# Gated output one state earlier, skip product ahead of the rows, every gather two states late, and a narrower wait for the split products, in an eight-core state-space and attention kernel

## The chip, the cores and the metric

One Trainium2 chip, eight cores. Every core runs the same program on its own copy of the data (each takes its own half of one batch element in the attention part through a small `half` input). The time is device microseconds of the slowest core. The engines are named as in the profile: PE is TensorE (PEld its weight loads), DVE is VectorE, ACT is ScalarE, POOL is GpSimd, SP issues the DMAs.

## The reference, cut to what matters

The first layer runs two stages of a selective state-space block over `x` of shape (4, 128, 64, 64), read as 4 sequences of 4096 tokens with 128 channels. Of one stage, with `E` = 256 inner channels and `N` = 16 states:

```python
xz = un @ W_in[i]                      # un: normed u
xm, z = xz[..., :E], xz[..., E:]
xm = silu(causal_depthwise_conv(xm) + conv_b[i])
dbl = xm @ W_xp[i]                     # rows: dt (8), B (16), C (16)
dt = softplus(dbl[..., :R] @ W_dt[i] + b_dt[i])
dA = exp(dt[..., None] * A)
dBx = dt[..., None] * Bm[:, :, None, :] * xm[..., None]
h = dA_t * h + dBx_t                   # scan over the tokens
y = einsum('ben,bn->be', h, C_t)
y = ys + Dp[i] * xm                    # skip product
y = y * silu(z)                        # gated output
out = u + y @ W_out[i]
```

Then come `out + residual`, an attention over 4096 tokens with scores of a squared distance, and a mixture of eight experts with the two best of each token. The change touches the first layer only.

## The kernel before, in words

**Tiles and stages.** The tokens are cut into tiles of 512 columns. Stage 0 has 32 tiles (four sequences of eight), stage 1 has 8 (one sequence). The 256 inner channels are two halves of 128 partitions. A tile goes through its 16 states one by one, and each engine has its own queue, written out by hand in a function `ssm` per engine, with semaphores between them. Work for tile t+1 (convolution's end, silu, rows, time step, gates) and t+2 (norm, first convolution taps) is put between the states of tile t at the places that the tables `PE_AT`, `ACT_AT`, `DVE_AT` and `POOL_AT` name, and so is the end of tile t-1 (gated output, output product, residual).

**One state n of tile t.**
- ScalarE writes the decay `exp(dt * A)` of both halves to a ring `work` of six slots, two states ahead (L641). For the nine states of `SPLIT` half 1's decay goes to the PSUM bank `psum_u[1]` instead (L647, `decay_in_bank`), as soon as both scans of the state before are done.
- DVE multiplies `dtx_banks` with the row of B for both halves (L784, `inputs`); in a split state only half 0, into `psum_u[0]` (L781), while POOL makes half 1's product two states ahead (L895, `split_input`). Then DVE scans half 0 and half 1 (L803; half 1 of a split state L799). Before its product DVE waits for `scan_done` of both halves of the state before.
- POOL multiplies the scanned state with the row of C (L905, `read_out`) into a ring `hc` of three slots. It waits for `scan_done` of both halves and, for the slot, for `sum_done` of the state three before.
- PE adds `hc` into the two banks of `psum_y` with an identity matrix (L449, `gather`): four recorded PE instructions a state. The banks start with the skip product `D_diag * xm` (L442, `skip`, four instructions), which must wait until the gated output of the tile before has been read from the same banks (`y_done`).

**Once a tile.** DVE: `silu` (L767) behind the states 1 and 2, `gated` (L811, two instructions of one half each) of tile t-1 behind the `silu` of state 2, waiting for `sum_done` of all 16 gathers of that tile; `residual` behind 6, `statistics` (stage 0) behind 7, `series` behind 9 and 12, `gate` (L758, makes `zs`) behind 11 and 14. PE: `centre` (L377) of t+2 at state 2, `dbl` (L412) of t+1 at 3, `var` at 4, `step` (L424) at 5 and 7, `finish` (L432) at 5, `gate` at 10 and 13, `conv` (L402) of t+2 in halves of two taps at 13, 14, 15 and at state 0 of the next tile; its second half waits for `zs` of t+1. ScalarE: the copy of `dbl`'s rows (L584) at 4, the time step's chain between 5 and 11. POOL: `ratio` at 7 and 9, waiting for ScalarE's inverse, `step` at 10 and 13, `step_x` (L246) of t+1 at state 14 ahead of that state's product. ScalarE copies the result of `step_x` into `dtx_banks` (L621, `place_dtx`) at the end of the tile, and DVE's first product of the next tile waits for that copy.

Of the kernel before, what the change touches and what calls it, by code (L numbers as in the profile page):

```python
# [26 lines left out]
OPEN = 1  # L27


SP_AT = dict(store_bc=6)  # L30
PE_AT = dict(centre=2, dbl=3, skip=3, var=4, step=(5, 7), finish=5, gate=(10, 13), conv=((13, 14), (15, 16)))
ACT_AT = dict(x_sigmoid=(0, 1), affine=14, rows=4, centred=3, rstd=4, soft_a=(5, 7), soft_e=(5, 8),
              soft_w=(6, 9), squares=(8, 11), z_sigmoid=(10, 13), normed=12, kept=3)
DVE_AT = dict(silu=(1, 2), gated=2, residual=6, series=(9, 12), gate=(11, 14), statistics=7)
POOL_AT = dict(ratio=(7, 9), scale_rows=5, step=(10, 13), step_x=14)
LATE = 2

# [8 lines left out]
def hybrid_kernel(nc, x, bn_gamma, bn_beta, ln_gamma, ln_beta, W_in, conv_w, conv_b, W_xp, W_dt, b_dt, A_log, Dp,  # L46
# [11 lines left out]
    HALVES = E // P  # L58
# [18 lines left out]
    with ExitStack() as ctx:  # L77
# [3 lines left out]
        def sem(name):  # L81
            return ctx.enter_context(nc.semaphore(name))
# [35 lines left out]
        S = {n: sem(n) for n in names}  # L118
# [4 lines left out]
        def tile(t):  # L123
            return chunk(t % NCH)
# [68 lines left out]
        def norm_bank(t):  # L193
            return psum_y[1] if t in SECOND else bank_a
# [10 lines left out]
        def bc_loaded(g):  # L205

            return S[f"bc_loaded{g % BC_SLOTS}"], OPEN + 16 * (g // BC_SLOTS + 1)

        def bc_row(g, m):

            return bc_ring[:, g // BC_GROUP % BC_SLOTS, m * BC_GROUP + g % BC_GROUP, :]
# [77 lines left out]
        with nc.Block() as block:  # L289
# [78 lines left out]
            def _(pe):  # L368
                mm = pe.matmul
                AT = PE_AT  # L370

                def centre(t, read):

                    pe.wait_ge(S["leaky_done"], OPEN + t + 1)
                    if t not in SECOND:
                        pe.wait_ge(S[read], OPEN + t)
                    mm(norm_bank(t)[:, :], centre_w[:, :], tile(t), start=True, stop=True).then_inc(S["centred"], 1)  # L377

                def var(t):

                    pe.wait_ge(S["squares_ready"], OPEN + t + 1)
                    mm(norm_bank(t)[:, :], mean_w[:, :], SQ[:, :], start=True, stop=True).then_inc(S["var_ready"], 1)
# [10 lines left out]
                def conv(t, h, taps):  # L393

                    if 0 in taps:
                        pe.wait_ge(S["normed_ready"], OPEN + t + 1)
                        if t in SECOND:
                            pe.wait_ge(S[f"xm_ready{h}"], OPEN + t)
                        else:
                            pe.wait_ge(S[f"zs_ready{h}"], OPEN + t)  # L400
                    for k in taps:
                        last = mm(prep[h][:, :], w_cv[:, k, h * P:(h + 1) * P], un[:, t % 2, k:k + CH],  # L402
                                  start=k == 0, stop=k == TAPS - 1)
                    if TAPS - 1 in taps:
                        last.then_inc(S[f"conv_ready{h}"], 1)

                def dbl(t):

                    for h in range(HALVES):
                        pe.wait_ge(S[f"xm_ready{h}"], OPEN + t + 1)  # L410
                    for h in range(HALVES):
                        last = mm(rows_bank(t)[0:ROWS, :], w_xp[:, h, :], xm[:, t % 2, h, :],  # L412
                                  start=h == 0, stop=h == HALVES - 1)
                    last.then_inc(S["dbl_ready"], 1)

                def step(t, h, residuals, normed):

                    pe.wait_ge(S["rows_ready"], OPEN + t + 1)
                    if t not in FIRST:
                        if h == 0:  # L420
                            pe.wait_ge(S["var_ln"], OPEN + normed)
                        else:
                            pe.wait_ge(S["resid_done"], OPEN + residuals)
                    mm(step_bank(t, h)[:, :], w_dt[DT_ROW:ROWS, h * P:(h + 1) * P], xp_rows[DT_ROW:ROWS, :],  # L424
                       start=True, stop=True).then_inc(S[f"step_ready{h}"], 1)

                def finish(t, rows):

                    pe.wait_ge(S["y_done"], OPEN + (t + 1) * HALVES)
                    pe.wait_ge(S["rows_ready"], OPEN + rows)  # L430
                    for h in range(HALVES):
                        last = mm(bank_b[:, :], w_out[:, h, :], yg[:, h, :], start=h == 0, stop=h == HALVES - 1)  # L432
                    last.then_inc(S["out_ready"], 1)

                def skip(t):

                    pe.wait_ge(S["y_done"], OPEN + t * HALVES)
                    if t in FIRST:
                        pe.wait_ge(S["rows_ready"], OPEN + t + 1)
                        pe.wait_ge(S["var_ln"], OPEN + t + 2)  # L440
                    for h in range(HALVES):
                        mm(psum_y[h][:, :], D_diag[:, h, :], xm[:, t % 2, h, :], start=True,  # L442
                           stop=False).then_inc(S["skip_done"], 1)

                def gather(t, n):

                    pe.wait_ge(S["hc_done"], OPEN + t * N + n + 1)
                    for h in range(HALVES):
                        last = mm(psum_y[h][:, :], ident[:, :], hc[:, (t * N + n) % HRING, h, :], start=False,  # L449
                                  stop=n == N - 1)  # L450
                    last.then_inc(S["sum_done"], 1)

                def ssm(s, q):
                    t = T0[s] + q
                    mid, norm = q + 1 < COUNT[s], q + 2 < COUNT[s]
                    normed = t + 2 + norm
                    for k in range(N):
                        if q and mid and k + N == AT["conv"][1][1]:
                            conv(t + 1, 1, HALF_TAPS[1])
                        if norm and k == AT["centre"]:  # L460
                            centre(t + 2, "xm_ready0")
                        if mid and k == AT["dbl"]:
                            dbl(t + 1)
                        if norm and k == AT["var"]:
                            var(t + 2)
                        if mid and k in AT["step"]:
                            step(t + 1, AT["step"].index(k), t, normed)
                        if q and k == AT["finish"]:
                            finish(t - 1, t + 1 + mid)
                        if mid and k in AT["gate"]:  # L470
                            gate(t + 1, AT["gate"].index(k))
                        for h in range(HALVES):
                            if norm and k in AT["conv"][h]:
                                conv(t + 2, h, HALF_TAPS[AT["conv"][h].index(k)])
                        if k == AT["skip"]:
                            skip(t)
                        if q and k < LATE:
                            gather(t - 1, N + k - LATE)
                        if AT["skip"] <= k <= 2 * AT["skip"]:
                            gather(t, k - AT["skip"])  # L480
                        if k >= 2 * AT["skip"]:
                            gather(t, k - LATE)

                for s in range(STAGES):
                    t0 = T0[s]
# [256 lines left out]
            def _(dve):  # L742
                AT = DVE_AT

# [25 lines left out]
                def inputs(t, n):  # L770

                    g = t * N + n
                    if n % BC_GROUP == 0:
                        dve.wait_ge(*bc_loaded(g // BC_GROUP))
                    if n == 0:
                        dve.wait_ge(S["dtx_placed"], OPEN + t + 1)
                        for h in range(HALVES):
                            dve.wait_ge(S[f"zs_ready{h}"], OPEN + t + 1)
                    dve.wait_ge(S["scan_done"], OPEN + g * HALVES)
                    if n in SPLIT:  # L780
                        dve.tensor_tensor(psum_u[0][:, :], psum_dtx[0][:, :], bc_row(g, 0), ALU.mult).then_inc(S["inputs_done"], 1)  # L781
                        return
                    row = bc_row(g, 0).rearrange("p (o c) -> p o c", o=1).to_broadcast([P, HALVES, CH])
                    dve.tensor_tensor(u_banks[:, :, :], dtx_banks[:, :, :], row, ALU.mult).then_inc(S["inputs_done"], 1)  # L784

# [744 lines left out]
```

## Time and profile before

| | |
|---|---|
| median of 3 runs | 3119.67 us (3113.55 to 3187.41) |
| profiled execution, its own time | 3107.14 us |
| span of the slowest core in the profile | 3105.0 us (the eight cores: 3098.4 to 3105.0) |
| mean granted clock of TensorE | 0.919 to 0.921 of full speed |
| busy share of DVE, PE, POOL, ACT | 87%, 79%, 73%, 62% |

How to read it: one execution on the slowest core was profiled, and all times in the rows are of that execution, in microseconds from the start of its span. Busy shares are means over stages with different limits. PEclk is the clock that the chip granted to TensorE in a stretch, 1.00 being 2.4 GHz and 0.50 being 1.2 GHz. A number in square brackets behind a row is the idle time of the engine just before it, with the instruction that ended it.

### The profile page before, as it was taken

How to read it: one execution, taken by the hardware profiler on the slowest of the kernel's cores; microseconds unless marked ns; L12 is line 12 of the kernel's file. 1: busy time of each engine (PE TensorE's matmuls, PEld its weight loads, DVE VectorE, ACT ScalarE, POOL GpSimd, SP SyncE). 2: the span in 40 equal slices, each digit the busy share in tenths (PEclk: the TensorE clock that was granted, in tenths of full speed). 3: DMA queues.
4: the chain of work that ended last, by engine and by line, in shares of the span. 5: the costliest groups of instructions: out<-in, count | busy, mean ns of one | idle time of the engine just before them, and what ended most of it. 6: DMA issues, size and time to landing. Idle time of an engine off the chain costs nothing. (4 is left out here: it accounts for less than half of the span.)

```text
span 3105.0 us, 23638 instructions; the slowest of 8 cores (3098.4 to 3105.0 us)
## 1 busy us (share of the span) xinstructions
PE 2438.0 (79%) x5089; PEld 930.7 (30%) x5089; DVE 2714.9 (87%) x2874; ACT 1933.9 (62%) x3342; POOL 2268.2 (73%) x1248
## 2 busy tenths in 40 slices
PE   2778777787787877878778787775788787699999
PEld 1223232232232322323223232222233232244432
DVE  4899999999999999999999999997699999947765
ACT  3666666666666666666666666652766666356651
POOL 0778888888888888888888888886488888810000
PEclk9889999899998999989999899988889899999999
DMA  5665766656666566665666656663576666500000
GB/s 153 154 140 136 162 145 146 143 136 158 146 145 147 136 156 146 146 149 136 153 145 149 149 136 149 149 149 80 133 178 145 146 136 160 111 8 0 0 1 14
DMA packets 84223, 393.39 MB, mean 127 GB/s; under 512 B 18520, under 2 KB 21232, under 8 KB 42480
## 3 DMA queue, kind: packets, MB, share of 16 engines
q1 hardware_dynamic: 84080, 391.89, 55.3%
q14 instruction: 102, 0.84, 0.1%
q8 instruction: 41, 0.67, 0.1%
HBM read 348.87 MB, written 42.99 MB: 126 GB/s over the span
## 5 line engine op out<-in xcount | busy, mean ns | idle before, releaser
L905 POOL TENSOR_TENSOR hc<-work,bc_ring 128x1024 f32<-128x1024 f32 x640 | 1507.0, 2361 | 343.0 <-PE y_banks L449 259.6
L449 PE MATMUL y_banks<-hc,ident 128*128 128x512 f32 x2560 | 1222.8, 609 | 310.3 <-POOL hc L905 310.3
L803 DVE TENSOR_TENSOR_SCAN work<-work,kept,u_banks 128x512 f32<-128x512 f32 x805 | 1003.9, 1273 | 19.8
L449 PEld LDWEIGHTS y_banks<-hc,ident 128*128 128x128 f32 x2560 | 466.9, 191 | 1016.0 <-POOL hc L905 517.8
L641 ACT ACTIVATE work<-dt_s,A_s 128x512 f32<-128x512 f32 x920 | 627.9, 708 | 42.7 <-POOL dt_s L237 41.0
L647 ACT ACTIVATE u_banks<-dt_s,A_s 128x512 f32<-128x512 f32 x360 | 246.9, 686 | 391.8 <-DVE work L803 255.0
L895 POOL TENSOR_TENSOR up<-dtx,bc_ring 128x512 f32<-128x512 f32 x360 | 459.3, 1276 | 0.0
L784 DVE TENSOR_TENSOR u_banks<-dtx_banks,bc_ring 128x1024 f32<-128x1024 f32 x280 | 344.8, 1232 | 96.6 <-ACT dtx_banks L621 83.9
L799 DVE TENSOR_TENSOR_SCAN work<-u_banks,kept,up 128x512 f32<-128x512 f32 x315 | 397.2, 1261 | 26.2 <-ACT u_banks L647 26.2
L402 PE MATMUL prep_banks<-un,w_cv 128*128 128x512 f32 x640 | 312.7, 615 | 20.4 <-ACT un L548 20.4
L781 DVE TENSOR_TENSOR u_banks<-dtx_banks,bc_ring 128x512 f32<-128x512 f32 x360 | 249.7, 694 | 7.1
L412 PE MATMUL prep_banks<-xm,w_xp 128*40 128x512 f32 x152 | 137.0, 1057 | 104.4 <-DVE xm L767 104.4
L402 PEld LDWEIGHTS prep_banks<-un,w_cv 128*128 128x128 f32 x640 | 127.9, 201 | 192.2 <-issue 177.1
L377 PE MATMUL prep_banks<-X,centre_w 128*128 128x512 f32 x76 | 67.2, 981 | 136.4 <-DVE xm L767 92.9
L1296 ACT ACTIVATE e<-t0s,nk 128x512 f32<-128x512 f32 x128 | 91.9, 721 | 96.5 <-DVE t0s L1356 95.5
L803 DVE TENSOR_TENSOR_SCAN work<-work,cols,u_banks 128x512 f32<-128x512 f32 x115 | 143.4, 1272 | 2.8
L226 POOL TENSOR_TENSOR ln<-ln 128x512 f32<-128x512 f32 x38 | 48.4, 1272 | 120.2 <-ACT ln L542 120.2
L442 PE MATMUL y_banks<-xm,D_diag 128*128 128x512 f32 x160 | 121.1, 901 | 11.8 <-DVE yg L811 11.8
L390 PE MATMUL prep_banks<-un,w_z 128*128 128x512 f32 x152 | 91.0, 683 | 42.3 <-DVE sp_s L752 42.3
L555 ACT ACTIVATE sp_a<-prep_banks 128x512 f32<-128x512 f32 x76 | 45.4, 597 | 118.6 <-PE prep_banks L390 118.6
L559 ACT ACTIVATE sp_a<-sp_a,cols 128x512 f32<-128x512 f32 x160 | 115.5, 722 | 5.2
L590 ACT ACTIVATE sp_a<-prep_banks,evec 128x512 f32<-128x512 f32 x76 | 52.2, 687 | 89.6 <-PE prep_banks L424 89.6
(224 smaller groups left out, 2847.6 us busy)
## 6 DMA issues: line engine op xcount, KB each, us to landing
bc_ring<-bc_rows_dram SPq DMA_DIRECT2D x320, 1024.0 KB, 8.6
bc_rows_dram<-xp_rows SPq DMA_DIRECT2D x40, 1024.0 KB, 13.4
X<-in_x_dram SPq DMA_DIRECT2D x5, 2048.0 KB, 16.8
work<-in_L_conv_conv_w_dram SPq DMA_DIRECT2D x2, 512.0 KB
out_dram<-X SPq DMA_DIRECT2D x4, 256.0 KB, 2.1
ew<-in_L_ffn_expert_w_dram SPq DMA_DIRECT2D x1, 512.0 KB
work<-in_L_conv_W_in_dram SPq DMA_DIRECT2D x2, 128.0 KB
w_z<-in_L_conv_W_in_dram SPq DMA_DIRECT2D x2, 128.0 KB
```

The costliest lines, as they stand in the source:

```text
L402: last = mm(prep[h][:, :], w_cv[:, k, h * P:(h + 1) * P], un[:, t % 2, k:k + CH], start=k == 0, stop=k == TAPS - 1)
L412: last = mm(rows_bank(t)[0:ROWS, :], w_xp[:, h, :], xm[:, t % 2, h, :], start=h == 0, stop=h == HALVES - 1)
L442: mm(psum_y[h][:, :], D_diag[:, h, :], xm[:, t % 2, h, :], start=True, stop=False).then_inc(S["skip_done"], 1)
L449: last = mm(psum_y[h][:, :], ident[:, :], hc[:, (t * N + n) % HRING, h, :], start=False, stop=n == N - 1)
L641: go(work[:, g % WRING, h, :], dt_s[:, t % 2, h, :], ACT.Exp, scale=A_s[:, stage_of(t) * HALVES + h, n:n + 1]).then_inc(S["decay_ready"], 1)
L647: go(psum_u[1][:, :], dt_s[:, t % 2, 1, :], ACT.Exp, scale=A_s[:, stage_of(t) * HALVES + 1, n:n + 1]).then_inc(S["decay_banked"], 1)
L781: dve.tensor_tensor(psum_u[0][:, :], psum_dtx[0][:, :], bc_row(g, 0), ALU.mult).then_inc(S["inputs_done"], 1)
L784: dve.tensor_tensor(u_banks[:, :, :], dtx_banks[:, :, :], row, ALU.mult).then_inc(S["inputs_done"], 1)
L799: dve.tensor_tensor_scan(slot, psum_u[1][:, :], up[:, i % UP_SLOTS, :], first, ALU.mult, ALU.add).then_inc(S["scan_done"], 1)
L803: dve.tensor_tensor_scan(slot, slot, psum_u[h][:, :], first, ALU.mult, ALU.add).then_inc(S["scan_done"], 1)
L895: TT(up[:, i % UP_SLOTS, :], dtx[:, 1, :], bc_row(g, 0), ALU.mult).then_inc(S["up_done"], 1)
L905: TT(hc[:, g % HRING, :, :], work[:, g % WRING, :, :], bc_row(g, 1).rearrange("p (o c) -> p o c", o=1).to_broadcast([P, HALVES, CH]), ALU. ...
```

## The change

`PE_AT["skip"]` goes from 3 to 2 and `skip(t)` stands ahead of `dbl(t + 1)` in PE's queue (behind `centre(t + 2)`). The gathers are issued two states late throughout: gather n at state n+2, where before gathers 0 to 3 were issued at the states 3 to 6 and from state 6 on two states late (two gathers at state 6). `DVE_AT["gated"]` goes from 2 to 1: the gated output of tile t-1 stands behind state 1 and its `silu`, ahead of state 2. And DVE's product of a split state waits for the scan of half 0 of the state before, no longer for that of half 1 as well.

```diff
-PE_AT = dict(centre=2, dbl=3, skip=3, var=4, step=(5, 7), ...)
+PE_AT = dict(centre=2, skip=2, dbl=3, var=4, step=(5, 7), ...)
-DVE_AT = dict(silu=(1, 2), gated=2, residual=6, ...)
+DVE_AT = dict(silu=(1, 2), gated=1, residual=6, ...)
@@ PE, ssm
                             centre(t + 2, "xm_ready0")
+                        if k == AT["skip"]:
+                            skip(t)
                         if mid and k == AT["dbl"]:
                             dbl(t + 1)
...
-                        if k == AT["skip"]:
-                            skip(t)
-                        if q and k < LATE:
+                        if k >= LATE:
+                            gather(t, k - LATE)
+                        elif q:
                             gather(t - 1, N + k - LATE)
-                        if AT["skip"] <= k <= 2 * AT["skip"]:
-                            gather(t, k - AT["skip"])
-                        if k >= 2 * AT["skip"]:
-                            gather(t, k - LATE)
@@ DVE, inputs
-                    dve.wait_ge(S["scan_done"], OPEN + g * HALVES)
                     if n in SPLIT:
+                        dve.wait_ge(S["scan_done"], OPEN + (g - 1) * HALVES + 1)
                         dve.tensor_tensor(psum_u[0][:, :], psum_dtx[0][:, :], bc_row(g, 0), ALU.mult)...
                         return
+                    dve.wait_ge(S["scan_done"], OPEN + g * HALVES)
```

## Rows read from the trace of the kernel before

**Rows 1.** The page: busy time of each engine.

```profile
PE 2438.0 (79%) x5089; PEld 930.7 (30%) x5089; DVE 2714.9 (87%) x2874; ACT 1933.9 (62%) x3342; POOL 2268.2 (73%) x1248
```

**Rows 2.** Busy time by stretch: one tile, then stretches for the granted clock (PEclk).

```profile
core 0: us, PE busy (x) PEld busy (x) DVE busy (x) ACT busy (x) POOL busy (x), PEclk, DMA share, GB/s
989.40:1054.25 64.85, 51.38 (x106) 19.18 (x105) 60.91 (x60) 43.19 (x76) 56.74 (x32) 0.92 0.64 146
998.00:1007.00 9.00, 6.78 (x8) 1.56 (x8) 8.79 (x11) 4.03 (x8) 4.95 (x3) 0.50 0.73 164
1008.00:1021.00 13.00, 13.00 (x31) 5.22 (x30) 12.76 (x13) 8.31 (x16) 10.47 (x6) 1.00 0.38 81
1026.00:1041.00 15.00, 7.58 (x16) 2.90 (x17) 14.76 (x17) 12.15 (x23) 15.00 (x10) 1.00 0.93 232
2189.00:2205.00 16.00, 7.01 (x9) 2.38 (x9) 7.15 (x10) 14.94 (x25) 1.26 (x1) 0.50 0.81 182
```

**Rows 3.** Waits, whole run: us in total, times, longest us.

```profile
POOL hc L905 <- PE y_banks L449: 259.6, 42, 6.8
...
DVE u_banks L784 <- ACT dtx_banks L621: 83.9, 40, 3.1
...
DVE work L799 <- ACT u_banks L647: 30.3, 39, 1.1
```

**Rows 4.** Timeline, first half of the tile that starts at 989.40 (start, us, engine, line).

```profile
988.22 4.68 POOL L905 TENSOR_TENSOR hc<-work,bc_ring 128x1024 f32<-128x1024 f32 x2
...
989.40 1.23 DVE L784 TENSOR_TENSOR u_banks<-dtx_banks,bc_ring 128x1024 f32<-128x1024 f32 x1 [1.74 <-ACT dtx_banks L621]
...
992.96 1.98 PE L449 MATMUL y_banks<-hc,ident 128*128 128x512 f32 x4 [0.34 <-POOL hc L905]
...
996.79 0.72 DVE L767 SCALAR_TENSOR_TENSOR xm<-prep_banks,evec,sg 128x512 f32<-128x512 f32 x1
...
997.66 2.05 PE L377 MATMUL prep_banks<-X,centre_w 128*128 128x512 f32 x2 [2.72 <-DVE xm L767]
...
1001.70 1.27 DVE L811 TENSOR_TENSOR yg<-zs,y_banks 128x512 f32<-128x512 f32 x2
...
1001.93 3.61 PE L412 MATMUL prep_banks<-xm,w_xp 128*40 128x512 f32 x4 [2.22 <-DVE xm L767]
...
1004.82 1.26 DVE L799 TENSOR_TENSOR_SCAN work<-u_banks,kept,up 128x512 f32<-128x512 f32 x1
...
1005.47 3.00 PE L442 MATMUL y_banks<-xm,D_diag 128*128 128x512 f32 x4
...
1006.18 0.70 DVE L781 TENSOR_TENSOR u_banks<-dtx_banks,bc_ring 128x512 f32<-128x512 f32 x1
```

**Rows 5.** Timeline, the same tile from the first gather on.

```profile
1007.96 0.56 ACT L584 COPY xp_rows<-prep_banks 40x512 f32<-40x512 f32 x1
1008.11 1.26 DVE L799 TENSOR_TENSOR_SCAN work<-u_banks,kept,up 128x512 f32<-128x512 f32 x1
...
1010.26 2.36 POOL L905 TENSOR_TENSOR hc<-work,bc_ring 128x1024 f32<-128x1024 f32 x1 [6.59 <-PE y_banks L449]
...
1012.89 2.35 POOL L905 TENSOR_TENSOR hc<-work,bc_ring 128x1024 f32<-128x1024 f32 x1 [0.27 <-issue]
...
1015.56 5.31 PE L449 MATMUL y_banks<-hc,ident 128*128 128x512 f32 x12
...
1021.96 0.69 ACT L590 ACTIVATE sp_a<-prep_banks,evec 128x512 f32<-128x512 f32 x1 [1.52 <-PE prep_banks L424]
...
1023.90 1.28 DVE L799 TENSOR_TENSOR_SCAN work<-u_banks,kept,up 128x512 f32<-128x512 f32 x1 [0.77 <-ACT u_banks L647]
```

**Rows 6.** Timeline, end of that tile and start of the next.

```profile
1048.40 0.66 DVE L758 TENSOR_TENSOR zs<-sg,prep_banks 128x512 f32<-128x512 f32 x1
...
1050.76 2.36 POOL L246 TENSOR_TENSOR dtx<-dt_s,xm 128x1024 f32<-128x1024 f32 x1
...
1053.15 1.02 ACT L621 COPY dtx_banks<-dtx 128x1024 f32<-128x1024 f32 x1 [2.50 <-POOL dtx L246]
...
1054.26 1.23 DVE L784 TENSOR_TENSOR u_banks<-dtx_banks,bc_ring 128x1024 f32<-128x1024 f32 x1 [2.09 <-ACT dtx_banks L621]
```

More of the change, by code:

```diff
@@ L30 @@
 SP_AT = dict(store_bc=6)
-PE_AT = dict(centre=2, dbl=3, skip=3, var=4, step=(5, 7), finish=5, gate=(10, 13), conv=((13, 14), (15, 16)))
+PE_AT = dict(centre=2, skip=2, dbl=3, var=4, step=(5, 7), finish=5, gate=(10, 13), conv=((13, 14), (15, 16)))
 ACT_AT = dict(x_sigmoid=(0, 1), affine=14, rows=4, centred=3, rstd=4, soft_a=(5, 7), soft_e=(5, 8),
               soft_w=(6, 9), squares=(8, 11), z_sigmoid=(10, 13), normed=12, kept=3)
-DVE_AT = dict(silu=(1, 2), gated=2, residual=6, series=(9, 12), gate=(11, 14), statistics=7)
+DVE_AT = dict(silu=(1, 2), gated=1, residual=6, series=(9, 12), gate=(11, 14), statistics=7)
 POOL_AT = dict(ratio=(7, 9), scale_rows=5, step=(10, 13), step_x=14)
```

## Prediction

> **What bounds the kernel now.** I read the views from coarse to fine. The page comes first: DVE is busy for 87% of the span, POOL for 73%, averages over the tile loop and the attention and expert part behind it [rows 1]. So the loop has to be read by itself. The busy time of one tile shows two full engines: a period of 64.85 us, in which DVE works 60.91 and POOL 56.74 [rows 2]. I call the start of a tile T (here 989.40) and name its 16 states 0 to 15. DVE idles or drains for 3.94 us of a tile, POOL for 8.11.
>
> The waits of the whole run say where. POOL waits 259.6 us for `y_banks` of PE, about once a tile, 6.5 us each; DVE waits 83.9 us at the start of the 40 tiles for the copy into `dtx_banks`, and 30.3 us for a decay in a bank [rows 3]. The timeline links these into one loop. At 996.79 `silu` 0 runs, then state 2, `silu` 1, and `gated` at 1001.70. Only then does PE start `dbl` (L412), behind it `skip` (L442) at 1005.47, behind that the first gather [rows 4]. `hc` has three slots, so the product of state 3 waits for gather 0 and begins at 1010.26 after 6.59 us of idleness, though its scan ended at 1006.08 [rows 4, 5]. From state 4's product at 1012.89 POOL has no hole left (15.00 busy of 15 between 1026 and 1041 [rows 2]) until `step_x` ends at 1050.76 + 2.36 = 1053.12. The copy ends at 1054.17, and DVE, which was finished at 1054.26 - 2.09 = 1052.17, starts the next tile [rows 6]. So the period is set by the loop DVE (silu 1) -> PE (dbl, skip, gather 0) -> POOL's unbroken queue -> ScalarE copy -> DVE. DVE is only 3 us behind it as a bound.
>
> **The change part by part.**
>
> *Earlier gated output, skip and first gathers.* Nothing is computed more or less; no DMA moves in SP's queue, and on POOL nothing moves. On DVE `gated` (two products, 1.27 us) changes places with state 2's product and scans and `silu` 1, so DVE's sum stays. It can run behind `silu` 0, at 996.79 + 0.64 = 997.43, that is T + 8.0. It waits for gather 15 of the tile before, which ended at 992.96 + 1.98 = 994.94, T + 5.5 [rows 4]: 2.5 us of room. Queued behind that wait on DVE are state 2 and `silu` 1; PE's `skip` waits for it too. `silu` 1 comes 1.27 us later, at about 1002.3, and `dbl` waits for its end at 1003.0.
>
> PE's new order in state 2 is `centre`, `skip`, gather 0, then `dbl`, gather 1, `var`, gather 2. The old rows give two paces: `dbl`, four matmuls from 1001.93 to 1005.47, about 0.85 us each, under a granted clock of 0.50 (1.2 GHz); and 12 gather matmuls in 5.31 us, 0.43 each, at 1.00 (2.4 GHz) [rows 2, 4, 5]. `centre` starts at 997.66 and takes two slow matmuls, to 999.4; `gated` is done at 998.7. `skip` at the slow pace ends at 1002.8, gather 0 at 1006.2 slow or 1004.5 fast. State 3's scan ends at 1006.08, so POOL's product starts near 1006.2 instead of 1010.26: the 6.6 us wait is gone, and 4.1 of it is time, the rest was waiting for the scan anyway.
>
> What is late next is state 4. Its scan ends at 1009.37 [rows 5], so its product cannot start before about 1009.45: 3.4 us earlier than 1012.89. It also needs gather 1. With the full clock back by 1005, `dbl` and gather 1 end by 1008 and the 3.4 holds. If the low clock lasts to 1007.5 as now, gather 0 ends at 1006.2, `dbl` at 1008.8, gather 1 at 1010.5, the product starts at 1010.7, and 2.2 is left. From there POOL's queue is the same unbroken one, so `dtx_banks` is ready 3.4 or 2.2 us earlier.
>
> *What else this moves.* `dbl` ends at 1007 to 1008.8 instead of 1005.5; ScalarE only came to copy its rows at 1007.96 [rows 5], so this costs 0 to 0.9 there. In exchange PE has no hole between `centre` and `dbl` (2.22 idle before [rows 4]), so `finish`, the gathers up to 4 and `step` 1 come up to 2.5 us earlier. The 1.52 us that ScalarE waits for `step` 1 goes, and with it DVE's 0.77 us wait for the decay of state 8 [rows 5]. With the overlap of about 0.08 us that unhindered DVE instructions show (1.27 us for two products of 0.68), that is worth 0.85 a tile on DVE.
>
> *The split wait.* Now the split product waits for both scans of the state before, the second of which ran just ahead of it in the same queue. The row before the product of state 4 ends at 1006.08 and the product begins at 1006.18: 0.10 us of gap against an overlap of 0.08 elsewhere [rows 4]. Waiting for the scan before that one, long done, gives back 0.18. Of the nine split states only 4 and 11 have a scan directly ahead of the product; ahead of 3, 7, 8, 10, 12, 13 and 15 stands a silu, a residual, the statistics, a series or a gate, which already covers the wait. State 11's gap should be smaller, since an odd state has one wait less to clear (no `bc_loaded`); I take 0.11 there, between nothing and 0.18. Sum 0.29 a tile, if DVE is the bound; its cover for the decay of half 1 is the first scan, about as long as the second (1.26 us), as before. The Trainium skill (VectorE: DVE Perf Modes, The DRAIN you can't avoid) speaks against this edit: a semaphore after each DVE operation costs nothing over one at the end. By it the 0.29 is zero and the total about 11 us less; the 0.10 us gap of the row disagrees, so I keep the 0.29.
>
> **The sum.** DVE's own end of tile becomes 1052.17 - 0.85 - 0.29 = 1051.03, and with a gap of 0.10 the next tile starts at 1051.13, 3.13 us earlier. POOL's loop would allow 1054.26 - 3.4 = 1050.86 at the full clock and 1052.06 with the low stretch where it is. So the period is 61.7 (DVE is the bound) or 62.65 (the loop still is). I take 62.0, 2.85 less, nearer the first, because PE's sparse stretch ahead of `centre` shrinks. It occurs in 38 of the 40 tiles; the last one of each stage has no `step_x`, and gets only the 0.3. 38 x 2.85 + 1 = 109 us. The profiled execution took 3107.14 us (span 3105.0), so 2998. The median of the three runs shown is 3119.67, 0.4% above it: 2998 x 1.004 = 3010, and as two of the three runs lie at 3113.55 and 3119.67 I say **3008**. The two ends are 38 x 3.13 + 1 = 120, which is 2999 on the median's scale, and 38 x 2.2 + 1 = 85, which is 3034. Stage 1 has no statistics, 0.67 us less DVE work in seven tiles, which can take off another 4. Below that nothing is left on DVE to win. The forecast's own range is 2985 to 3035.
>
> **The rivals.**
>
> *A part comes back through ScalarE.* `dbl` stands behind `skip` and gather 0, so rows, time step and the second inverse come late, while POOL now wants its ratio 1 two to three us sooner. For it: ScalarE's 0.9 us above, and a margin between inverse and ratio that is only about 1.7 us now. Against it: `step` 1 comes earlier by more. It would leave 1.2 to 2.0 us a tile of the gain: 46 to 76 us, 3043 to 3073.
>
> *The clock falls over the last gathers.* The last five blocks of four PE instructions (two halves of `conv` with gathers 13, 14, 15) follow the gate product `zs`, which ended at 1049.06 [rows 6], 3.2 us ahead of the new T. At 0.43 they need 8.6 us and end at T + 5.4, 2.6 ahead of `gated`. The low stretch of 9 us at half clock [rows 2] stands behind T + 8 today; ahead of it PE was idle for 2.72 us and worked for 1.98 [rows 4]. If it came ahead of T + 8 instead, 4.5 us would be lost and `gated` would hold DVE 1.9 us; the period is 63.6, the gain 1.25 x 38 = 48 us, and with a POOL loop that also gets late somewhat less: 3072 to 3095. A rule of the Trainium skill bears on it (Perfetto Trace Analysis, Matmul Optimizations): matmuls should come back to back in batches, since the engine scales with its use, and this change breaks up a batch of 12 gather matmuls. Against it: between 1026 and 1041 PE was busy for only 7.58 of 15 us and the clock stayed at 1.00 [rows 2].
>
> *Slower.* The same mechanism, whole: all five blocks at the half clock. They take 17.2 us and end at T + 14.0, 6.0 late; DVE stands at the new wait in state 1 with state 2, `silu` 1 and so `dbl` behind it. The period is 61.7 + 6.0 = 67.7, 38 x 2.9 = 110 us more: 3230. It decides from the point where the last gathers end later than T + 8.0 + 3.1. Such a long stretch exists between the stages (16 us at 0.50), where PE worked 7.01 of 16 [rows 2], but in no tile's middle.
>
> *It does not do what it says*, since `gated` might be held by gather 15 anyway: excluded as far as 2.5 us of room go.
>
> **How the numbers follow.** Chances: forecast 0.73, part back through ScalarE 0.12, clock over the last gathers 0.08, slower 0.04, and 0.03 for no change for a reason I don't see. The range for 8 in 10 takes the forecast and the nearer half of the first rival: 2982 to 3050. A measurement of this kernel tells 2% (62 us) from no change, so faster means below 3057: forecast, most of the first rival: 0.83. Within 2%: 0.13. Slower: 0.04.
>
> **What the next profile would show.** Right: `gated` (L811) stands between `silu` 0 and state 2 without idle time; POOL's wait for `y_banks` falls from 259.6 to under 40; DVE's wait for `dtx_banks` from 83.9 to under 30; tiles start every 61.7 to 62.6 us; the gap ahead of the product of state 4 goes from +0.10 to an overlap. Wrong: idle time of DVE ahead of L811, a POOL wait for ScalarE's inverse ahead of the ratio, or a granted clock of 0.50 in the last 3 us of a tile.

## The result, and the profile after

The changed kernel is faster: the ratio to the kernel before is 0.9626, 95% interval 0.9597 to 0.9656. On the scale of the median shown before (3119.67 us) that is 3003 us; 3008 was forecast. Its own median of six runs is 3031.91 us, because in three of the six the cores of one die ran at a lower TensorE clock; these are left out of the ratio and of all that follows. The profiled execution took 2988.92 us against 3107.14, 118 less; 109 was forecast, between 85 and 120.

The page of the profile after (span, busy time, granted clock in tenths over 40 slices):

```profile
span 2986.8 us, 23638 instructions; the slowest of 8 cores (2977.6 to 2986.8 us)
...
PE 2437.7 (82%) x5089; PEld 952.4 (32%) x5089; DVE 2699.8 (90%) x2874; ACT 1932.0 (65%) x3342; POOL 2269.3 (76%) x1248
...
PEclk9877999999999989999999999998778999999999
```

DVE is busy for 90% of the span, where it was 87% [rows 1]: the same work in a shorter time. One tile of the changed kernel, a stretch from T + 7.9 to T + 11.4 of the tile behind it, and a stretch ahead of an early tile (columns: length, busy time and instructions of each engine, granted clock, DMA):

```profile
core 6: us, PE busy (x) PEld busy (x) DVE busy (x) ACT busy (x) POOL busy (x), PEclk, DMA share, GB/s
1009.16:1070.86 61.70, 51.64 (x105) 20.20 (x104) 60.62 (x61) 43.11 (x76) 56.73 (x32) 0.92 0.68 154
1078.80:1082.30 3.50, 3.18 (x4) 1.47 (x5) 3.46 (x5) 0.00 (x0) 3.25 (x2) 0.51 0.60 131
252.80:259.60 6.80, 6.11 (x8) 2.02 (x7) 6.63 (x7) 3.89 (x8) 6.80 (x4) 0.50 0.51 117
```

The tile is 61.70 us long where it was 64.85 [rows 2]; DVE works 60.62 of it, POOL 56.73. The low clock from about T + 8 to T + 18 [rows 2] has become a stretch of 3.5 us in some tiles and is absent there in others; over the span TensorE was at the low clock for 331 to 347 us by core, where it was 492 to 506. From tile 4 on every tile of stage 0 starts 61.65 to 61.71 us after the last (one of 62.0), and those of stage 1 settle at 61.3. The waits of the whole run that answer to [rows 3] (us in total, times, longest):

```profile
POOL hc L904 <- DVE work L802: 106.6, 85, 9.0
...
POOL hc L904 <- DVE work L798: 85.8, 83, 1.4
...
POOL hc L904 <- PE y_banks L449: 27.3, 18, 1.9
...
DVE yg L810 <- PE y_banks L449: 17.3, 7, 4.6
...
DVE u_banks L783 <- ACT dtx_banks L619: 7.3, 9, 1.6
```

POOL's wait for `y_banks` fell from 259.6 to 27.3 us, DVE's wait for the copy into `dtx_banks` from 83.9 to 7.3, and its wait for the decay of state 8 (30.3) is down to a single 0.5. POOL waits for DVE's scans instead, 192.4 us in all (70.6 before): it has caught up with DVE. The timeline of the tile that starts at T = 1009.16, against [rows 4, 5]:

```profile
1009.16 1.23 DVE L783 TENSOR_TENSOR u_banks<-dtx_banks,bc_ring 128x1024 f32<-128x1024 f32 x1
...
1011.46 3.60 PE L449 MATMUL y_banks<-hc,ident 128*128 128x512 f32 x8
...
1016.55 0.73 DVE L765 SCALAR_TENSOR_TENSOR xm<-prep_banks,evec,sg 128x512 f32<-128x512 f32 x1
...
1017.19 1.28 DVE L810 TENSOR_TENSOR yg<-zs,y_banks 128x512 f32<-128x512 f32 x2
...
1019.26 2.64 PE L442 MATMUL y_banks<-xm,D_diag 128*128 128x512 f32 x4
...
1021.74 1.88 PE L449 MATMUL y_banks<-hc,ident 128*128 128x512 f32 x4
...
1023.55 1.91 PE L412 MATMUL prep_banks<-xm,w_xp 128*40 128x512 f32 x4
...
1024.58 1.26 DVE L798 TENSOR_TENSOR_SCAN work<-u_banks,kept,up 128x512 f32<-128x512 f32 x1
...
1025.75 0.67 DVE L779 TENSOR_TENSOR u_banks<-dtx_banks,bc_ring 128x512 f32<-128x512 f32 x1
...
1025.98 2.36 POOL L904 TENSOR_TENSOR hc<-work,bc_ring 128x1024 f32<-128x1024 f32 x1 [1.36 <-DVE work L798]
...
1027.66 1.26 DVE L798 TENSOR_TENSOR_SCAN work<-u_banks,kept,up 128x512 f32<-128x512 f32 x1
...
1029.09 2.35 POOL L904 TENSOR_TENSOR hc<-work,bc_ring 128x1024 f32<-128x1024 f32 x1 [0.75 <-DVE work L798]
```

Gather 15 of the tile before ends at T + 5.9, `gated` stands behind `silu` 0 at T + 8.03 with no idle time, `skip` at T + 10.1, gather 0 at T + 12.6, and only then `dbl`. State 3's product starts at T + 16.82 (it was T + 20.86), right behind its scan, and state 4's at T + 19.93 (it was T + 23.49), also right behind its scan. Gather 0 ended at T + 14.5 and gather 1 at T + 18.2, each before the product that needs it could start anyway. The product of state 4 on DVE (L779) starts 0.09 us before the scan ahead of it ends, at 1025.84: the gap of +0.10 has become an overlap. At the tile's end the copy and the next tile's first product, against [rows 6]:

```profile
1069.35 1.02 ACT L619 COPY dtx_banks<-dtx 128x1024 f32<-128x1024 f32 x1 [0.23 <-POOL dtx L246]
...
1070.86 1.23 DVE L783 TENSOR_TENSOR u_banks<-dtx_banks,bc_ring 128x1024 f32<-128x1024 f32 x1
```

DVE starts 0.49 us behind the end of the copy; it was 0.09 before, after an idle time of 2.09. The bound has changed hands from the loop through POOL to DVE's own queue. The 3.2 us of a tile are 1.95 of the wait at its start (2.08 to 0.13, medians over the tiles), 0.85 at state 8 and 0.29 at the states 4 and 11; what is left, 0.1, stands in no one place.

### The profile page after: what moved, and what is told of

The parts are those of the page before. It is cut to its first block and busy times, and to the rows that moved or that the text cites. A ratio compares the mean times of both kernels' runs of the same rounds, so it can differ in the third digit from the quotient of the medians.

```text
span 2986.8 us, 23638 instructions; the slowest of 8 cores (2977.6 to 2986.8 us)
## 1 busy us (share of the span) xinstructions
PE 2437.7 (82%) x5089; PEld 952.4 (32%) x5089; DVE 2699.8 (90%) x2874; ACT 1932.0 (65%) x3342; POOL 2269.3 (76%) x1248
## 5 line engine op out<-in xcount | busy, mean ns | idle before, releaser
L449 PE MATMUL y_banks<-hc,ident 128*128 128x512 f32 x2560 | 1285.6, 638 | 137.0 <-POOL hc L904 136.9
L449 PEld LDWEIGHTS y_banks<-hc,ident 128*128 128x128 f32 x2560 | 506.4, 204 | 886.1 <-issue 603.5
L402 PE MATMUL prep_banks<-un,w_cv 128*128 128x512 f32 x640 | 318.7, 625 | 20.9 <-ACT un L546 20.9
L390 PE MATMUL prep_banks<-un,w_z 128*128 128x512 f32 x152 | 108.9, 806 | 182.3 <-DVE sp_s L750 182.3
L779 DVE TENSOR_TENSOR u_banks<-dtx_banks,bc_ring 128x512 f32<-128x512 f32 x360 | 246.7, 685 | 0.0
L377 PE MATMUL prep_banks<-X,centre_w 128*128 128x512 f32 x76 | 52.4, 779 | 115.0 <-DVE xm L765 71.8
L442 PE MATMUL y_banks<-xm,D_diag 128*128 128x512 f32 x160 | 110.9, 832 | 15.1 <-DVE yg L810 15.0
L424 PE MATMUL prep_banks<-xp_rows,w_dt 8*128 8x512 f32 x152 | 87.4, 655 | 31.5 <-DVE X L815 31.5
L390 PEld LDWEIGHTS prep_banks<-un,w_z 128*128 128x128 f32 x152 | 27.2, 223 | 249.7 <-DVE sp_s L750 248.6
```

The lines of the kernel that those rows point to most:

```text
L390: mm(gate_bank(t, h)[:, :], w_z[:, h * P:(h + 1) * P], un[:, t % 2, HIST:HIST + CH], start=True, stop=True).then_inc(S[f"z_ready{h}"], 1)
```

## The experiments

Here "period" is the median distance of tile starts in stage 0 of the profiled execution, on a core whose clock is one of the higher of the eight; T is the start of a tile. Ratios are to the kernel before.

**e1: without the narrower wait.**

```diff
 # DVE inputs, changed kernel
-                    if n in SPLIT:
-                        dve.wait_ge(S["scan_done"], OPEN + (g - 1) * HALVES + 1)
+                    dve.wait_ge(S["scan_done"], OPEN + g * HALVES)
+                    if n in SPLIT:
```

> The changed kernel with the old wait of the split products (both scans of the state before). Theory (DVE is the bound now): the gaps ahead of the products of states 4 and 11 come back, 0.29 us a tile, the period is 61.67 + 0.29 = 61.96, and a profiled execution takes 2989 + 12 = 3001 us. Rival 1 (the narrower wait was a main part of the gain): above 3030. Rival 2 (a rule of the Trainium skill, VectorE: DVE Perf Modes, The DRAIN you can't avoid: a semaphore costs nothing): period unchanged at 61.67.

Period 62.02, ratio 0.9727 (0.9688 to 0.9766). The profiled execution took 3006.7 us, 6 more than forecast, since more of the tiles waited at the gated output. The narrower wait is worth 0.35 us a tile, about a tenth of the 3.2, and 18 us of the 118 between the profiled executions. Both rivals fall. With the old wait the products of the states 4 and 11 start 0.10 and 0.04 us behind the end of the scan ahead (medians), without it 0.08 before that end.

**e2: the narrower wait alone.**

```diff
 # DVE inputs, kernel before
+                    if n in SPLIT:
+                        dve.wait_ge(S["scan_done"], OPEN + (g - 1) * HALVES + 1)
-                    dve.wait_ge(S["scan_done"], OPEN + g * HALVES)
-                    if n in SPLIT:
```

> The kernel before with the narrower wait of the split products alone. Theory (the loop over PE's skip and POOL's queue sets the period before, DVE does not): the two gaps close, but the 0.29 us goes into DVE's wait at the start of a tile, which grows from 2.1 to 2.4; period 64.85, time unchanged at 3107 within 3. Rival (DVE sets the period before): 0.29 x 40 = 12 us less.

Period 64.84, ratio 0.9993 (0.9954 to 1.0032). DVE's gap at the start of a tile grew from 2.08 to 2.24 and the one at state 8 from 0.77 to 0.94: what the edit saves turns into waiting. Before, DVE was not the bound, and the rival falls.

**e3: the gated output alone.**

```diff
-DVE_AT = dict(silu=(1, 2), gated=2, ...)
+DVE_AT = dict(silu=(1, 2), gated=1, ...)
```

> The kernel before with the gated output behind state 1 instead of state 2, and nothing else: PE still has dbl, skip, gather 0 in this order. Theory (loop): silu 1 and so dbl, skip and gather 0 come 1.27 us later, POOL's queue and the start of the next tile too; period 64.85 + 1.3 = 66.1, 3107 + 48 = 3155 us. Rival (POOL's wait for gather 0 is spare time): only the order of DVE changes, 3107.

A miss: 3155 us was expected. The period is 64.85, and the spans of the four cores with the higher clocks are 3101.6 to 3104.5 us, as before; there is no ratio for this kernel. PE and POOL in the tile that starts at 989.48:

```profile
1003.21 3.42 PE L412 MATMUL prep_banks<-xm,w_xp 128*40 128x512 f32 x4 [4.37 <-DVE xm L767]
...
1006.56 1.98 PE L442 MATMUL y_banks<-xm,D_diag 128*128 128x512 f32 x4
...
1008.38 1.88 PE L449 MATMUL y_banks<-hc,ident 128*128 128x512 f32 x4
...
1010.34 2.35 POOL L905 TENSOR_TENSOR hc<-work,bc_ring 128x1024 f32<-128x1024 f32 x1 [5.39 <-PE y_banks L449]
```

`dbl` did start 1.2 us later (T + 13.73, was T + 12.53). But `skip` took 1.8 us to the first gather and not 2.8 [rows 4], because the low clock had ended when it ran, and POOL's product of state 3 starts at T + 20.86, exactly as before. So the start of `dbl` does not set that time alone; the clock under `dbl` and `skip` does too. The rival's number came true, but not its reason: e12 shows that POOL's wait for gather 0 is not spare time.

**e4: the kernel before with `step_x` ahead of the product of state 13.**

```diff
-POOL_AT = dict(..., step_x=14)
+POOL_AT = dict(..., step_x=13)
```

> The kernel before with POOL's step_x ahead of the product of state 13 instead of state 14, nothing else. Theory (the loop ends in POOL's unbroken queue up to step_x): dtx_banks is ready 2.35 us earlier, DVE's wait of about 2.0 at the start of a tile goes, and DVE's own sum with the gap at state 8 left in is the next bound: period 64.85 - 1.99 = 62.9, 3107 - 76 = 3031 us, although POOL still waits 6 us a tile for gather 0. Rival (POOL's wait for gather 0 itself is what costs): that wait is still there, period 64.85, 3107 us.

Period 62.03, spans of the four cores with the higher clocks 3003 to 3006 us. The ratio, 0.9832 (0.9522 to 1.0141), is too wide to tell anything; the reading rests on the period and on these spans. The waits of core 0, against [rows 3]:

```profile
POOL hc L905 <- PE y_banks L449: 206.8, 67, 6.3
...
DVE work L799 <- ACT u_banks L647: 7.4, 8, 1.3
...
DVE u_banks L784 <- ACT dtx_banks L621: 5.1, 4, 1.6
```

POOL still waits 206.8 us for `y_banks`. The rival falls: that wait cost time only through the queue that follows it. The gain is 0.9 us a tile more than expected: the product of state 4 also starts 1.1 us earlier (T + 22.40), and DVE's wait at state 8 falls from 30.3 us in the run to 7.4, while the mean clock of PE in a tile rose from 0.92 to 0.94.

**e5: the changed kernel with the gated output back behind state 2.**

```diff
-DVE_AT = dict(silu=(1, 2), gated=1, ...)
+DVE_AT = dict(silu=(1, 2), gated=2, ...)
```

> The changed kernel with the gated output back behind the silu of state 2; skip stays ahead of dbl. Theory: skip now waits for a gated output that ends 13.6 us into the tile, and dbl stands behind skip and gather 0; the product of state 3 starts about as late as in the kernel before, that of state 4 (it needs gather 1, behind dbl) up to 1 us later; period 64.0 to 65.5, near 3105 us: moving skip and the gathers without the gated output gives nothing. Rival (the order of skip and dbl on PE alone is what gave the gain): 62, 2990 us.

Period 64.86, ratio 0.9961 (0.9944 to 0.9979; 3096 us). The tile that starts at 984.99:

```profile
984.99 1.23 DVE L783 TENSOR_TENSOR u_banks<-dtx_banks,bc_ring 128x1024 f32<-128x1024 f32 x1 [0.70 <-ACT dtx_banks L619]
...
998.62 3.78 PE L442 MATMUL y_banks<-xm,D_diag 128*128 128x512 f32 x4 [3.32 <-DVE yg L810]
...
1002.19 2.36 PE L449 MATMUL y_banks<-hc,ident 128*128 128x512 f32 x4
...
1004.48 1.91 PE L412 MATMUL prep_banks<-xm,w_xp 128*40 128x512 f32 x4
...
1008.45 2.37 POOL L904 TENSOR_TENSOR hc<-work,bc_ring 128x1024 f32<-128x1024 f32 x1 [1.46 <-PE y_banks L449]
```

`skip` waits for the gated output until T + 13.6, `dbl` stands behind it at T + 19.5, gathers 1 behind that, and state 4's product starts at T + 23.46, where it stood in the kernel before (T + 23.49). The rival falls: the order on PE alone gives nothing in a settled tile, and with e3 the two moves need each other. The 12 us that the ratio shows lie mainly in the first tile of each stage, which takes 60.1 us where it took 65.0 and 64.8.

**e6: more work for PE, in the kernel before.** The centring product is written three times into the same bank; the result is the same.

```diff
 # PE centre
+                    for _ in range(2 if t not in SECOND else 0):
+                        mm(norm_bank(t)[:, :], centre_w[:, :], tile(t), start=True, stop=True)
                     mm(norm_bank(t)[:, :], centre_w[:, :], tile(t), start=True, stop=True)...
```

> The kernel before with the centring product of each tile written three times into the same bank (same result), which fills PE's idle time ahead of dbl with four more PE instructions. Clock theory (before, the wait for gather 0 is as long as it is because dbl and skip run at 1.2 GHz in a low stretch of 10.2 us that follows PE's idle time): the low stretch gets shorter than 7 us, gather 0 ends up to 2.3 us earlier, the period falls from 64.85 to about 62.9, 3031 us, with more work on PE. Rival (clock follows something else): the added slow products delay dbl by up to 0.9 us, the period is 64.85 to 65.8, 3107 to 3145 us.

Ratio 0.9699 (0.968 to 0.9718), period 62.14: with four more PE instructions in each tile and nothing else, most of the gain of the change is there. The tile that starts at 1016.74, then its stretch from `centre` to gather 0:

```profile
core 0: us, PE busy (x) PEld busy (x) DVE busy (x) ACT busy (x) POOL busy (x), PEclk, DMA share, GB/s
1016.74:1078.88 62.14, 50.84 (x110) 19.88 (x109) 60.80 (x60) 43.41 (x76) 56.78 (x32) 0.97 0.66 153
1025.00:1034.80 9.80, 8.35 (x19) 3.22 (x20) 9.59 (x11) 4.50 (x9) 5.32 (x3) 1.00 0.60 134
```

```profile
1029.27 1.88 PE L414 MATMUL prep_banks<-xm,w_xp 128*40 128x512 f32 x4 [1.45 <-DVE xm L769]
...
1031.08 1.98 PE L444 MATMUL y_banks<-xm,D_diag 128*128 128x512 f32 x4
...
1032.90 1.88 PE L451 MATMUL y_banks<-hc,ident 128*128 128x512 f32 x4
...
1034.86 2.35 POOL L907 TENSOR_TENSOR hc<-work,bc_ring 128x1024 f32<-128x1024 f32 x1 [3.84 <-PE y_banks L451]
```

The granted clock is 1.00 where it was 0.50 [rows 2]. `dbl` starts at T + 12.53 as before, but `dbl` and `skip` take 1.8 us each (3.5 and 2.8 before), and POOL's product of state 3 starts at T + 18.1 instead of T + 20.86. The period falls by 2.7 where 2.0 was expected.

**e12: e3 and e6 together.**

```diff
-DVE_AT = dict(silu=(1, 2), gated=2, ...)
+DVE_AT = dict(silu=(1, 2), gated=1, ...)
 # and the repeated centring product of e6
```

> The gated output alone moved ahead of state 2, as in e3_gated_only, and the centring product written three times, as in e6_before_centre3. Clock theory (in e3 the 1.27 us by which dbl started later was swallowed because the low clock ended before skip ran, so skip took 1.8 instead of 2.8 us; with the clock high in both, nothing swallows it): period 62.2 + 1.3 = 63.5, 3010 + 48 = 3058 us. Rival (dbl's start does not matter for the loop): 62.2, 3010 us, as with the repeated product alone.

Period 64.94, ratio 0.9999 (0.9988 to 1.0011). Both forecasts miss. The rival falls: against e6 the later `dbl` costs 2.8 us a tile. But that is more than the 1.27 of the sum, because the clock did not stay high. The tile that starts at 992.24, with the stretch of `dbl`:

```profile
core 1: us, PE busy (x) PEld busy (x) DVE busy (x) ACT busy (x) POOL busy (x), PEclk, DMA share, GB/s
992.24:1057.14 64.90, 52.12 (x109) 20.00 (x108) 60.90 (x60) 43.09 (x76) 56.77 (x32) 0.95 0.63 146
1005.80:1009.20 3.40, 3.23 (x4) 0.58 (x4) 3.26 (x5) 2.81 (x7) 1.90 (x1) 0.51 0.70 157
```

```profile
1005.97 3.44 PE L414 MATMUL prep_banks<-xm,w_xp 128*40 128x512 f32 x4 [2.65 <-DVE xm L769]
...
1009.34 1.99 PE L444 MATMUL y_banks<-xm,D_diag 128*128 128x512 f32 x4
...
1011.16 1.88 PE L451 MATMUL y_banks<-hc,ident 128*128 128x512 f32 x4
...
1013.12 2.36 POOL L907 TENSOR_TENSOR hc<-work,bc_ring 128x1024 f32<-128x1024 f32 x1 [5.42 <-PE y_banks L451]
```

The clock fell to 0.51 just while `dbl` ran, behind PE's idle time of 2.65 us, and `dbl` took 3.4 us instead of 1.8. 1.2 us of later start and 1.6 us of slow clock make the 2.8. The clock is low for 357 to 373 us of the span here (by core), for 316 to 333 in e6 and for 492 to 506 in the kernel before, whose period is within 0.1 us of e12's: which matmuls it covers counts more than how long it lasts.

**e7: the changed kernel with state 14 split as well.**

```diff
-SPLIT = (3, 4, 7, 8, 10, 11, 12, 13, 15)
+SPLIT = (3, 4, 7, 8, 10, 11, 12, 13, 14, 15)
```

> The changed kernel with state 14 a split state as well: DVE's product shrinks from 1.23 to 0.69 us and loses the 0.10 us gap, 0.72 us less a tile; POOL gets one more product of 1.28 us between state 4 and step_x. Theory (POOL's unbroken queue from state 4 to step_x stands only 0.4 us behind DVE as a bound): the period is 61.3 + 1.3 = 62.6, 2989 + 35 = 3024 us, and DVE waits about 1.5 us for dtx_banks again. Rival (DVE is the only bound, POOL has 5 us to spare): period 60.95, 2961 us.

Period 62.51 (62.50 to 62.53 on all eight cores), profiled execution 3014.38 us, ratio 0.9767 (0.9656 to 0.9879). Less work for DVE made a tile 0.85 us longer than in the changed kernel, though the ratios' intervals touch: POOL's queue from state 4 to the copy grew by 1.2 us, one product, and now stands behind DVE's sum. The copy and DVE's start, with DVE's wait back:

```profile
1079.94 1.02 ACT L619 COPY dtx_banks<-dtx 128x1024 f32<-128x1024 f32 x1 [2.17 <-POOL dtx L246]
...
1081.05 1.23 DVE L783 TENSOR_TENSOR u_banks<-dtx_banks,bc_ring 128x1024 f32<-128x1024 f32 x1 [1.67 <-ACT dtx_banks L619]
```

**e8: state 14 split, and `step_x` ahead of the product of state 13.**

```diff
-SPLIT = (3, 4, 7, 8, 10, 11, 12, 13, 15)
+SPLIT = (3, 4, 7, 8, 10, 11, 12, 13, 14, 15)
-POOL_AT = dict(..., step_x=14)
+POOL_AT = dict(..., step_x=13)
```

> The kernel with state 14 split, and step_x ahead of the product of state 13 instead of 14, which takes 2.36 us out of POOL's queue ahead of step_x. Theory: DVE's saving of 0.72 us counts in full, as POOL (58.0 + 1.3 = 59.3 us of work) follows; period 60.95, 2989 - 27 = 2962 us, faster than both kernels. Rival (POOL's total or a late gather 15 holds DVE at the gated output): period 61.7 or more, 2989 us.

Ratio 0.952 (0.9503 to 0.9536), median 2958.8 us, period 60.95: the fastest of all, by 5% over the kernel before and by about 1% over the changed one. One tile:

```profile
core 0: us, PE busy (x) PEld busy (x) DVE busy (x) ACT busy (x) POOL busy (x), PEclk, DMA share, GB/s
994.30:1055.21 60.91, 50.85 (x104) 19.45 (x104) 59.93 (x60) 43.40 (x77) 57.93 (x33) 0.94 0.67 155
```

DVE works 59.93 us of the tile and POOL 57.93, one instruction more than in [rows 2].

**e9: the changed kernel with `step_x` earlier.**

```diff
-POOL_AT = dict(..., step_x=14)
+POOL_AT = dict(..., step_x=13)
```

> The changed kernel with step_x ahead of the product of state 13 instead of 14, nothing else. Theory: in stage 0 DVE alone is the bound, so the period stays at 61.67; in stage 1, where DVE has no statistics, POOL's queue is the bound at 61.28 and gives way to DVE's sum, near 60.95; 7 x 0.33 = 2 us less, and a little from the two stretches of three tiles at the start of each stage; 2984 to 2989 us. Rival (the copy into dtx_banks still costs 0.1 to 1.4 us in stage 0): 61.5, 2980 us.

Period 61.67 in stage 0, 61.08 in stage 1 (61.28 before this edit); profiled execution 2988.89 us. As expected in stage 0: `step_x` ends 2.1 us earlier (T - 3.67 where it was T - 1.55), the copy into `dtx_banks` only 0.33 earlier (T - 0.83, was T - 0.50), as it also waits for DVE's last product and stands behind a decay in ScalarE's queue, and nothing follows, since DVE is the bound. In stage 1 the gain is 0.2 where 0.33 was expected.

**e10: states 6 and 14 split.**

```diff
-SPLIT = (3, 4, 7, 8, 10, 11, 12, 13, 15)
+SPLIT = (3, 4, 6, 7, 8, 10, 11, 12, 13, 14, 15)
-POOL_AT = dict(..., step_x=14)
+POOL_AT = dict(..., step_x=13)
```

> States 6 and 14 split as well, step_x ahead of the product of state 13. DVE's sum falls to 61.67 - 1.44 = 60.23. POOL's queue from state 4's scan to the copy was 61.3 with neither, 62.5 with one more product, 60.2 with one more and step_x earlier; two more make 61.4. Theory (the longer of the two is the period): 61.4, slower than with state 14 alone (60.95): 2955 + 17 = 2972 us. Rival (DVE alone counts): 60.2, 2927 us.

On core 2, at the high clock, the period is 61.26 and the span 2970.8, close to the theory (61.4, 2972). The product of state 4 starts 0.8 us later there (T + 20.75), because POOL's extra product for state 6 stands just ahead of it. As a time the forecast is missed: the profiled execution took 3008.52 us, because on core 6, the slowest, the last gathers came late and DVE waited for them at the gated output in most tiles, 1.84 us at the median (0.29 on core 2); its tiles take 60.8 to 63.8 us, 62.9 at the median.

**e11: e8 with the centring product written twice.**

```diff
 # PE centre, kernel of e8
+                    if t not in SECOND:
+                        mm(norm_bank(t)[:, :], centre_w[:, :], tile(t), start=True, stop=True)
```

> State 14 split, step_x ahead of state 13's product, and the centring product written twice (same result), which gives PE two more instructions where it used to idle ahead of skip. Without it some tiles take 61.5 to 63.0 instead of 60.95 because gather 15 is late and DVE waits at the gated output. Clock theory: the low stretches get fewer or shorter and these tiles vanish, 10 tiles x 0.6 = 6 us less, near 2949 us. Rival (the low clock follows what PE does elsewhere in a tile, or the added product only delays skip): 2955 us or up to 10 more.

No gain: the two cores with the highest clock took 2955.2 and 2951.7 us, in the range of e8 (2949.9 to 2956.7), with period 60.95 and still some tiles of 61.5. The profiled execution took 2991.47 us, set by four cores with mean clocks of 0.903 to 0.910; it ran on another chip than e8, whose cores had 0.945 to 0.947, so what the second product does on such cores stays open. On the cores that can be compared, more PE work at this place does nothing for the gathers at the end of a tile.

**One number ties the runs.** Start of state 4's product on POOL against the period (medians over the tiles of stage 0):

| kernel | product of state 4 | period | difference |
|---|---|---|---|
| before | T + 23.49 | 64.85 | 41.4 |
| e2, e3, e5 | T + 23.48, 23.48, 23.46 | 64.84, 64.85, 64.86 | 41.4 |
| e12 | T + 23.60 | 64.94 | 41.3 |
| e6 | T + 20.76 | 62.14 | 41.4 |
| e7 (one more product on POOL) | T + 19.93 | 62.51 | 42.6 |
| after (DVE's sum 61.67 is longer) | T + 19.92 | 61.65 | 41.7 |
| e1 (DVE's sum is longer) | T + 20.14 | 62.02 | 41.9 |
| e10, core 2 (two more products, one of them ahead of state 4's; `step_x` earlier) | T + 20.75 | 61.26 | 40.5 |
| e4, e8 (`step_x` earlier; DVE's sum is longer) | T + 22.40, 19.93 | 62.03, 60.93 | 39.6, 41.0 |

The period is the longer of two numbers: 41.4 us behind the start of state 4's product (POOL's unbroken queue and the copy; 1.2 more for a further product in it, about 2.4 less with `step_x` one product earlier), and DVE's own sum. The table by itself shows no cause, as both numbers of a row come from one trace. The cause is shown by e6, which changes only what comes before that start, and by e4 and e7, which change what follows it.

## Why the prediction was right, point by point

- **The loop over POOL's queue as the bound.** Right, and shown by e2, e4, e6 and e7: the period follows the start of state 4's product plus 41.4 us.
- **What starts the loop.** Here a step failed, without harm to the sum. The prediction wrote "the period is set by the loop DVE (silu 1) -> PE (dbl, skip, gather 0)". By that, 1.27 us later for `silu` 1 should be 1.27 us a tile. e3 gave nothing and, at the higher clock, e12 2.8. PE's link from `dbl` to gather 0 is 3.6 or 6.4 us long, by the clock, and e6 gains 2.7 us a tile by the clock alone, in the old order. So it is not shown that the new order gains by its order: it takes gather 0 out from behind `dbl`, but 2.7 of the 3.2 could be had in the old order by keeping the clock up. Without the narrower wait the new order has a period of 62.02 (e1), the old one at the high clock 62.14 (e6). What the new order does is to make the loop less dependent on the clock: the changed kernel's tiles with and without the short low stretch behind T + 8 are equally long within 0.1 us, as the product of state 3 waits for its scan in both. The gathers were not moved two states late by themselves; what that part is worth stays open.
- **The size.** State 3's product was put at 1006.2, T + 16.8, and measured at T + 16.82; state 4's at T + 20.05, measured T + 19.93. Both bounds of the period were worked out (61.7 and 62.65) and the 62.0 between them was taken; the lower was right, 61.65 to 61.71. That the choice leant towards it had a reason, PE's sparse stretch that shrinks, and the low clock did get shorter; the 62.0 itself was a guess between two bounds. It explains 38 x 0.3 = 11 us of the difference; the tiles that waited at the gated output gave some of it back.
- **State 8's wait and the split wait.** The first went as forecast. The second was put at 0.29 us a tile, and e1 measures 0.35; alone (e2) it is worth nothing, as the condition "if DVE is the bound" had it. The 0.11 taken for state 11 was measured as 0.12. The Trainium skill (VectorE: DVE Perf Modes, The DRAIN you can't avoid) reports that eight copies with a semaphore after each take as long as with one after the last. The prediction and e1 read this as a rule for a wait as well; for a wait on the instruction just ahead it does not hold here, as the gap of state 4's product shows, +0.10 with the wait and -0.08 us without it (medians), and the measurement decides.
- **The part back through ScalarE.** It did not happen. The rows of `dbl` are copied at T + 18.56 in both kernels, `step` 1 is taken up at T + 29.3 without a wait (T + 32.6 before, after 1.52 us of waiting), and no wait of POOL for ScalarE's inverse shows up.
- **The new wait at the gated output.** 2.5 us of room were counted; a settled tile has 2.1 (gather 15 at T + 5.9). The rival of the clock over the last gathers did happen, in tiles 1 to 3 and in the second and third of stage 1. Of tile 3, which starts at 265.92:

```profile
272.78 4.38 PE L449 MATMUL y_banks<-hc,ident 128*128 128x512 f32 x8
...
277.19 1.28 DVE L810 TENSOR_TENSOR yg<-zs,y_banks 128x512 f32<-128x512 f32 x2 [3.15 <-PE y_banks L449]
```

The clock was at 0.50 between 252.8 and 259.6, the convolutions and gathers behind it ran late, and DVE stood 3.15 us (1.49 in tile 2). It cost about 8 us in the run. That it did not spread to all tiles was argued from a row and not from a reason; e10 shows on two cores what it looks like when it does.
- **Gated output, skip and gathers as one.** That skip ahead of `dbl` needs the earlier gated output was the expectation of e5, and it held.

## What to carry to other kernels

Follow a loop through every queue to the point where a queue has no hole left, and time that point: here one start time plus 41.4 us gave the period of six kernels, while 206.8 us of POOL's waiting, left in place in e4, did not keep that kernel from most of the gain. When work is taken off the engine that looks full, check the one behind it (e7 became slower, e8, with one more place in a table changed, became the fastest). A link on TensorE has two lengths: look at the granted clock under exactly the matmuls of the chain before explaining a gain by their order.

## What the runs showed of the hardware that was not expected

- Repeating a useless matmul (four more PE instructions a tile) made the kernel 3.0% faster, as the granted clock from `centre` to gather 0 went from 0.50 to 1.00. A rule of the Trainium skill points there (Perfetto Trace Analysis, Matmul Optimizations: matmuls back to back in batches), and here the trace agrees. In e11 one repetition at the same place did nothing for the gathers at the end of a tile.
- Five kernels (before, e2, e3, e5, e12), which differ in DVE's order, in PE's order (e5) or in PE's work (e12), have periods of 64.84 to 64.94 us. In them the low clock stands at nearly the same place in tile after tile (it ends near T + 18 before and in e2 and e5, near T + 17 in e3, and between T + 16.8 and 18.0 in e12 but for one tile), and lies under `dbl` or `skip`; in e6 and in the changed kernel it moves from tile to tile. In e3 a later start of `dbl` was made up for by a faster `skip`, in e12 an earlier high clock was taken back by a slow `dbl`. Why the periods balance so closely stays open; it was not tried to hold the clock at one level.
- Between the best and the worst core of one execution of e10 lie 36 us (2970.8 and 3006.7), with mean clocks of 0.946 and 0.896: the cores with the low clock are the ones that wait at the gated output, 1.84 us at the median against 0.29, so a kernel with little room there seems to be sensitive to the clock of its core.
